# A graph layer with an expert layer: who asks for the expert weights, and in what order the last rows are finished

## The chip, the core and the metric

The kernel runs on one core of a Trainium2 chip. The engines are named as the profile names them: PE (matrix engine), DVE (vector engine), ACT (scalar engine), POOL (GpSimd) and SP (the engine that mostly issues DMAs). They run their own instruction streams in order and meet only at semaphores. The metric is the device time of one execution in microseconds (us); lower is better.

## The reference, cut to what matters

x has 3125 nodes of 256 numbers; 50000 edges (src, dst) are sorted by dst.

```python
feat = concat([xn[dst], xn[src] - xn[dst]])          # xn = layernorm(x)
msg  = relu(feat @ W1 + b1) @ W2 + b2                # graph layer
x    = x + segment_sum(msg, dst) / (deg + 1e-8)
xn   = layernorm(layernorm(x)) * gamma + beta
top_vals, top_idx = top_k(xn @ Wr + br, 2)           # 2 of 8 experts
w    = softmax(top_vals)
y    = sum over the two chosen e: w[e] * (gelu(xn @ fW1[e] + fb1[e]) @ fW2[e] + fb2[e])
out  = x + y
```

## The kernel before, in words

There are three stages. The **edge stage** gathers rows for 408 slots of edges and sums them per node. The **node stage** finishes the graph layer for 25 tiles of 128 nodes, normalises, and decides which two experts each node goes to. The **expert stage** takes 56 slots of up to 128 tokens of one expert each; POOL gathers a slot's rows from DRAM (`xm_rows`) and adds the results to the output with an indirect DMA.

The change lies in the node stage. For each tile t:

- ACT writes `bias_in` (line 1999) four tiles ahead, and POOL adds it into `x_all` (line 1970).
- For tiles 8 to 24, called late tiles here, PE transposes the sum (line 2039), ACT copies it out (line 1983), and PE multiplies it by W2 (line 2047) into one of four banks. The product for tile t may start only when DVE has emptied the bank of tile t - 4, so the fifth of these products waits for tile 8.
- DVE adds that to `x_all` (line 1759, `residual`), takes statistics (1764) and closes the variance (1768). POOL's addition for the tile must have come first.
- In groups of tiles listed in `ROOTS` (0, 3, 6, ... 21, 23, 25), ACT takes the square root (line 1988, `root`), and DVE inverts it and forms the shift (1773, 1778).
- ACT writes the normalised row tile `xt` (line 1993, `normalise`), which SP stores to `xm_rows` (line 1687). `xt` has four buffers: row t waits until the store of row t - 4 has landed.
- The choices are 16 small DVE steps (`decide`, lines 1787 to 1830), each waiting for the one before. They run once for tiles 0 to `PART` - 1, some steps in each round of the loop over tiles, and once for the rest at the end.

After the choices DVE raises `s_diff`. PE then counts (lines 2060, 2061), ACT takes the exponential (line 2024, which first loads an activation table), DVE forms the weights `tags`, scans the counts (line 1881), and places the tokens in slots with PE and ACT; the list of slots lets POOL gather the first tokens (line 1672).

SP's queue holds, in order: the store of `x_all` for tile t, the store of `xt` for tile t - 6, and after tiles 4, 8, 12, 16 and 20 the two loads of one expert's weights (`load_expert`, lines 1692 and 1693, 512 KB each). Experts 5 to 7 come behind all of these stores, and then biases and `tags`. POOL's other work in the stage is the constants (lines 1958 to 1962), put ahead of the addition of tile 4. Before this change POOL issues indirect DMAs only.

The order on ACT is written out: in round i a root is taken two rounds after its last tile, its rows become ready two rounds later, and up to two ready rows are normalised at the end of each round. So the root of the last two tiles stands behind the rows of rounds 25 and 26.

Of the kernel before, what the change touches and what calls it, by code (L numbers as in the profile page):

```python
# [28 lines left out]
P = 128  # L29
# [33 lines left out]
def ceil_div(a, b):  # L63
    return -(-a // b)
# [17 lines left out]
def build(nc, x, src, dst, g_w1, g_b1, g_w2, g_b2, gamma, beta, wr, br, f_w1, f_b1, f_w2, f_b2, out):  # L82
# [3 lines left out]
    NEXP = wr.shape[1]  # L86
    NT = ceil_div(N, P)
# [51 lines left out]
    with ctx:  # L139
        def sb(name, shape, dt=F32, stack=ctx):  # L140
            return stack.enter_context(nc.sbuf_tensor(name, shape, dt))

        def sem(name):
            return ctx.enter_context(nc.semaphore(name))
# [130 lines left out]
        fw1 = sb("fw1", [P, NEXP, KD, H])  # L275
        fw2 = sb("fw2", [P, NEXP, KH, D])
# [1356 lines left out]
        s_fw = sem("s_fw")  # L1633
# [41 lines left out]
        with nc.Block(no_gpsimd_drain=True) as block:  # L1675

            @block.sync
            def _(sp):
                XT_LAG = 6

                def store_x1(t):
                    sp.wait_ge(s_x1, t + 1)
                    sp.dma_start(out[t * P:(t + 1) * P, :], x_all[:, t, :]).then_inc(s_x1_st, 16)

                def store_xt(t):
                    sp.wait_ge(s_xt, t + 1)
                    sp.dma_start(xm_rows[t * P:(t + 1) * P, 0:D], xt[:, t % XT_RING, :]).then_inc(s_xt_st[t % XT_RING], 16)

                EARLY_EXPERTS = 5

                def load_expert(e):
                    sp.dma_start(fw1[:, e, :, :], f_w1[e].rearrange("(k p) h -> p k h", p=P)).then_inc(s_fw, 16)
                    sp.dma_start(fw2[:, e, :, :], f_w2[e].rearrange("(k p) d -> p k d", p=P)).then_inc(s_fw, 16)

                for t in range(NT):
                    store_x1(t)
                    if t >= XT_LAG:
                        store_xt(t - XT_LAG)
                    if t % 4 == 0 and 0 < t <= 4 * EARLY_EXPERTS:
                        load_expert(t // 4 - 1)  # L1700
                for t in range(NT - XT_LAG, NT):
                    store_xt(t)
                for e in range(EARLY_EXPERTS, NEXP):
                    load_expert(e)
                sp.dma_start(b1_rows[:], f_b1.rearrange("e (k p) -> (e k) p", p=P)).then_inc(s_bias, 16)
                for e in range(NEXP):
                    sp.dma_start(b2f[:, e, :], f_b2[e:e + 1, :].to_broadcast([P, D])).then_inc(s_bias, 16)
                for k in range(3):
                    sp.dma_start(out[(NT + k) * P:(NT + k + 1) * P, :], x_all[:, 0, :]).then_inc(s_x1_st, 16)
                sp.wait_ge(s_value, 1)  # L1710
                sp.dma_start(xm_rows.rearrange("(t p) d -> p t d", p=P)[:, :, D:], tags[:, :, :]).then_inc(s_tags, 16)
                sp.wait_ge(s_tags, 16)
                sp.wait_ge(s_x1_st, 16 * (NT + 3))
                for k in range(XT_RING):
                    sp.wait_ge(s_xt_st[k], 16 * len(range(k, NT, XT_RING)))
                sp.wait_ge(s_fw, 32 * NEXP)
                sp.wait_ge(s_bias, 16 * NEXP + 16)

            @block.vector
            def _(dve):  # L1720
# [30 lines left out]
                def residual(t):  # L1751
                    y = agg_all[:, t, :]
                    if t >= IN_LOOP:
                        y = late_bank[(t - IN_LOOP) % len(late_bank)]
                        dve.wait_ge(s_gnn, t - IN_LOOP + 1)
                        dve.scalar_tensor_tensor(out=logit[:, t, :], in0=y[:, D:D + NEXP], scalar=rdeg[:, t:t + 1],
                                                 in1=x_gain[:, t, :], op0=ALU.mult, op1=ALU.add).then_inc(s_logit, 1)
                    dve.wait_ge(s_res, t + 1)
                    dve.scalar_tensor_tensor(out=x_all[:, t, :], in0=y[:, 0:D], scalar=rdeg[:, t:t + 1],
                                             in1=x_all[:, t, :], op0=ALU.mult, op1=ALU.add).then_inc(s_x1, 1)  # L1760
# [9 lines left out]
                def invert(b):  # L1770
                    t0, t1 = ROOTS[b], ROOTS[b + 1]
                    dve.wait_ge(s_std2, t1)
                    dve.reciprocal(rstd2[:, t0:t1], std2[:, t0:t1]).then_inc(s_rstd, t1 - t0)
# [62 lines left out]
                then(dve.memset(earlier[:, 0:1, 0:1], 0.0))  # L1836
                LOGIT_STEPS = 5
                STEPS = LOGIT_STEPS + 11
                PART = 15
                for i in range(NT + 4):  # L1840
                    if i < NT:
                        residual(i)
                    for b in range(len(ROOTS) - 1):
                        if i == ROOTS[b + 1] + 3:
                            invert(b)
                    if 0 <= i - 1 < NT:
                        statistics(i - 1)
                    for b in range(len(ROOTS) - 1):
                        if i == ROOTS[b + 1] + 3:
                            negate(b)  # L1850
                    if 0 <= i - 2 < NT:
                        variance(i - 2)
                    if i > PART + 2:
                        for n in range(2 * (i - PART - 3), min(STEPS, 2 * (i - PART - 2))):
                            decide(n, 0, PART)
                for n in range(STEPS):
                    decide(n, PART, NT)
                now()
# [91 lines left out]

            @block.gpsimd
            def _(pool):
                def constants():
                    for v, pattern, base, up in ((eidx[:, :], [[P, MS]], 0, 0), (pair1[:, :, :], [[0, 2], [P, NT]], 1, 1),
                                                 (pad_row[:, :], [[0, MS3 // 3], [P, 3]], NT * P + 1, 1),
                                                 (turn_base[:, 0, :], [[16, MS3 // 3], [0, 3]], 0, 0),
                                                 (turn_base[:, 1, :], [[16, MS3 // 3], [0, 3]], 0, 0)):
                        pool.iota(v, pattern=pattern, base=base, channel_multiplier=up,
                                  allow_small_or_imprecise_dtypes=True).then_inc(s_eidx, 1)
                    pool.memset(same[:, :, :], 1.0).then_inc(s_eidx, 1)  # L1960
                    pool.wait_ge(s_eidx, 6)
                    pool.memset(same[:, :, 0:1], 0.0).then_inc(s_eidx, 1)

                pool.wait_ge(s_xback, 16 * NT)
                for t in range(NT + 1):
                    if t == CONST_AT:
                        constants()
                    if t < NT:
                        pool.wait_ge(s_bias_in, t + 1)
                        pool.tensor_tensor(x_all[:, t, :], x_all[:, t, :], bias_in[:, t % BIASES, :], ALU.add).then_inc(s_res, 1)  # L1970
                for k in range(XT_RING):
                    pool.wait_ge(s_xt_st[k], 16 * len(range(k, NT, XT_RING)))
                pool.wait_ge(s_tags, 16)
                pool.wait_ge(s_listed, 1)
                for i in range(FIRST_TOK):
                    gather_tok(pool, i)

            @block.scalar
            def _(actv):
# [10 lines left out]
                def normalise(t):  # L1990
                    actv.wait_ge(s_nmr2, t + 1)
                    wait_count(actv, s_xt_st[t % XT_RING], 16 * (t // XT_RING))
                    actv.activation(xt[:, t % XT_RING, :], x_all[:, t, :], ACT.Identity, bias=nmr2[:, t:t + 1],
                                    scale=rstd2[:, t:t + 1]).then_inc(s_xt, 1)
# [9 lines left out]
                ready = []  # L2004
                for t in range(BIASES):
                    bias(t)
                    if t < turned:
                        copy_aggT(t)
                for i in range(NT + 8):
                    for b in range(len(ROOTS) - 1):  # L2010
                        if i == ROOTS[b + 1] + 2:
                            root(b)
                        if i == ROOTS[b + 1] + 4:
                            ready += range(ROOTS[b], ROOTS[b + 1])
                    while turned < min(NT - IN_LOOP, max(min(len(late_bank) + 1, 4 * i // 5 + 2), i - 3)):
                        copy_aggT(turned)
                        turned += 1
                    bias(BIASES + i)
                    for t in ready[:2]:
                        normalise(t)  # L2020
                    del ready[:2]
                assert turned == NT - IN_LOOP and not ready
                actv.wait_ge(s_diff, 1)
                actv.activation(w_top[:, 1, :], top[:, 3, :], ACT.Exp).then_inc(s_wexp, 1)
# [252 lines left out]
```

## Time and profile before

| What | Value |
|---|---|
| Median of 3 runs | 896.62 us (893.15 to 898.15) |
| The profiled execution's own time | 892.7 us |
| Its span, first to last instruction | 891.0 us |
| PE busy in the span | 838.2 us (94%) |
| DVE, ACT, POOL busy | 642.1, 642.8, 578.1 us |
| Mean granted clock of PE | 0.992 of full speed |

The durations below come from the one profiled execution, in which the node stage lies at about 593 to 672 us of the span. "Releaser" is what ended an engine's idle time.

### The profile page before, as it was taken

The numbers are of one execution on the slowest core, as the hardware profiler recorded it, in microseconds if no ns is written. First come the engines' busy times: TensorE is split into PE (matmuls) and PEld (weight loads), VectorE is DVE, ScalarE is ACT, GpSimd is POOL, SyncE is SP. The second block draws the span as 40 slices with busy tenths as digits, with TensorE's granted clock in tenths as the row PEclk, the third lists the DMA queues.
The fourth block names the chain that finished last, engine by engine and source line by source line (L and its number), as shares of the span: only waits on it lengthen the run. The fifth ranks groups of instructions, "written<-read, shape, count | busy, mean of one in ns | idle before, by whom it ended". The sixth has DMA issues, their size and how long they took to land. (4 is left out here: it accounts for less than half of the span.)

```text
span 891.0 us, 16665 instructions
## 1 busy us (share of the span) xinstructions
PE 838.2 (94%) x4172; PEld 671.0 (75%) x4173; DVE 642.1 (72%) x1728; ACT 642.8 (72%) x1399; POOL 578.1 (65%) x591
## 2 busy tenths in 40 slices
PE   9988999999999989999989998889899999999997
PEld 5446888778887758767667666667688999999996
DVE  5947898889989877877878777766684445555553
ACT  4427888888998989988988898867664555555553
POOL 3227777777777777777777777725105677786865
PEclk9999999999999999999999999999999999999999
DMA  8447788778877788788777777828872344444444
GB/s 254 167 167 231 253 239 247 240 236 253 244 243 238 234 275 240 243 239 250 240 239 239 229 232 239 231 50 253 255 215 56 61 76 76 76 73 66 79 66 52
DMA packets 90975, 169.25 MB, mean 190 GB/s; under 512 B 17608, under 2 KB 56910, under 8 KB 90840
## 3 DMA queue, kind: packets, MB, share of 16 engines
q0 software_dynamic: 43696, 122.35, 49.9%
q1 hardware_dynamic: 46232, 44.79, 16.6%
q10 hardware_dynamic: 944, 0.92, 0.3%
q8 instruction: 43, 0.70, 0.3%
q14 instruction: 60, 0.49, 0.2%
HBM read 146.98 MB, written 21.43 MB: 189 GB/s over the span
## 5 line engine op out<-in xcount | busy, mean ns | idle before, releaser
L1034 POOL DMA_INDIRECT gath<-q_rows,idx_t x408 | 389.8, 955 | 136.8 <-issue 90.8
L1091 DVE SCALAR_TENSOR_TENSOR h_lo<-bank,h_hi 128x512 fp32r<-128x512 f32 x366 | 243.0, 683 | 56.3 <-ACT h_hi L1284 52.8
L1284 ACT ACTIVATE h_hi<-bank 128x512 fp32r<-128x512 f32 x366 | 215.8, 597 | 39.8 <-PE bank L1426 24.6
L1268 ACT ACTIVATE bank<-gath 128x512 f32<-128x512 f32 x366 | 219.8, 604 | 17.5 <-DMA gath<-q_rows,idx_t 10.3
L1425 PE MATMUL bank<-p_hi,ohT 128*128 x366 | 150.5, 411 | 25.7 <-ACT bank L1268 18.1
L1520 PE MATMUL agg_ps<-h_hi,oh 128*128 128x512 f32 x408 | 161.3, 395 | 2.7 <-DVE h_lo L1091 2.7
L1521 PE MATMUL agg_ps<-h_lo,oh 128*128 128x512 f32 x408 | 160.7, 394 | 0.0
L1426 PE MATMUL bank<-p_lo,ohT 128*128 x366 | 144.0, 393 | 0.0
L1425 PEld LDWEIGHTS bank<-p_hi,ohT 128*128 128x128 f32 x366 | 69.0, 188 | 67.1 <-issue 53.8
L2123 POOL DMA_INDIRECT out<-y_out,sca_i x56 | 92.2, 1646 | 41.1 <-issue 17.8
L2227 PE MATMUL bank<-tokT,fw_now 128*128 128x128 f32 x896 | 109.3, 275 | 0.8 <-ACT tokT L2183 0.8
L2193 ACT ACTIVATE actT<-bank,b1T 128x128 f32<-128x128 f32 x224 | 64.1, 367 | 61.4 <-PE bank L2227 61.4
L2239 PE MATMUL agg_ps<-fw,actT 128*128 x448 | 105.9, 380 | 0.2 <-issue 0.2
L2227 PEld LDWEIGHTS bank<-tokT,fw_now 128*128 128x128 f32 x896 | 104.5, 192 | 1.0 <-DVE fw_now L2146 1.0
L1672 POOL DMA_INDIRECT agg_all<-xm_rows,gat_i x56 | 59.0, 1053 | 62.9 <-DVEq L1928 37.1
L1077 DVE TENSOR_SCALAR oh<-iota_row,rel_t 128x128 fp32r<-128x128 f32 x408 | 91.9, 303 | 2.3 <-issue 2.3
L1520 PEld LDWEIGHTS agg_ps<-h_hi,oh 128*128 128x128 f32 x408 | 77.1, 189 | 21.1 <-issue 4.5
L2166 DVE TENSOR_TENSOR y_out<-agg_ps,b2f 128x256 f32<-128x256 f32 x56 | 23.8, 424 | 95.1 <-PE agg_ps L2239 78.5
L1521 PEld LDWEIGHTS agg_ps<-h_lo,oh 128*128 128x128 f32 x408 | 77.2, 189 | 14.6
L2239 PEld LDWEIGHTS agg_ps<-fw,actT 128*128 128x128 f32 x448 | 81.0, 191 | 9.1 <-issue 0.4
L1426 PEld LDWEIGHTS bank<-p_lo,ohT 128*128 128x128 f32 x366 | 69.1, 189 | 12.2
L2183 ACT ACTIVATE tokT<-bank,gain_T 128x128 f32<-128x128 f32 x112 | 45.0, 453 | 39.4 <-PE bank L2217 39.4
(305 smaller groups left out, 1106.0 us busy)
## 6 DMA issues: line engine op xcount, KB each, us to landing
rows_sb<-rel_blocks SPq DMA_DIRECT2D x102, 128.0 KB, 4.1
fw<-in_L_ffn_W SPq DMA_DIRECT2D x16, 512.0 KB, 5.3
gath<-q_rows,idx_t POOLq DMA_INDIRECT x408, 4.2
q_rows<-q_buf SPq DMA_DIRECT2D x25, 256.0 KB, 2.8
out<-x_all SPq DMA_DIRECT2D x28, 128.0 KB, 4.7
x_all<-in_x SPq DMA_DIRECT2D x25, 128.0 KB, 2.7
xm_rows<-xt SPq DMA_DIRECT2D x25, 128.0 KB, 3.9
x_all<-in_x SPq DMA_DIRECT2D x2, 640.0 KB, 10.8
```

Source lines behind the costliest of these rows:

```text
L1034: pool.indirect_dma_start(out=gath[:, j % RING, :], out_offset=None, in_=q_rows[:, :], in_offset=bass.IndirectOffsetOnAxis(ap=idx_t[:, j:j ...
L1077: ins = dve.tensor_scalar(oh[:, q % 4, k, :], iota_row[:], rel_t[:, bass.ds(local + k, 1)], None, ALU.is_equal)
L1091: dve.scalar_tensor_tensor(out=h_lo[:, j % LO_RING, :], in0=z_of(slot0, j), scalar=0.0, in1=h_hi[:, j % HI_RING, :].bitcast(F32), op0=ALU. ...
L1268: actv.activation(z_of(slot0, j), gath[:, j % RING, :], ACT.Copy).then_inc(s_seed, 1)
L1284: actv.activation(h_hi[:, j % HI_RING, :], z_of(slot0, j), ACT.Relu).then_inc(s_hi, 1)
L1425: pe.matmul(z, w, p_hi[:, tile, :], start=False, stop=True, skip_group_check=True)
L1426: pe.matmul(z, w, p_lo[:, tile, :], start=False, stop=True, skip_group_check=True).then_inc(s_exp, 1)
L1520: pe.matmul(agg_ps[:, par, :], w, h_hi[:, j % HI_RING, :], **more)
L1521: pe.matmul(agg_ps[:, par, :], w, h_lo[:, j % LO_RING, :], **more).then_inc(s_sum, 1)
L2123: pool.indirect_dma_start(out=out[:, :], out_offset=bass.IndirectOffsetOnAxis(ap=sca_i[:, i:i + 1], axis=0), in_=y_out[:, i % OUTS, :], in ...
L2227: ins = pe.matmul(bank[i % 2][:, h * P:(h + 1) * P], fw1_now[:, i % 2, k, h * P:(h + 1) * P], tokT[:, i % 2, k * P:(k + 1) * P], start=(k ...
L2239: ins = pe.matmul(agg_ps[:, i % 2, 0:D], actT[:, i % 2, k * P:(k + 1) * P], fw2[:, experts[i], k, :], start=(k == 0), stop=(k == KH - 1))
```

## The change

`PART` goes from 15 to 12 and the first part takes three steps a round instead of two. ACT normalises no rows in rounds 25 and 26, so the last root comes ahead of them, and the loop is one round longer. All weight loads leave SP's queue; POOL issues them, one expert (two DMAs) behind the additions of tiles 3, 7, 11, 15, 19 and 23, and experts 6 and 7 after the last addition.

```diff
 @block.sync
-                EARLY_EXPERTS = 5
-
-                def load_expert(e):
-                    sp.dma_start(fw1[:, e, :, :], f_w1[e].rearrange("(k p) h -> p k h", p=P)).then_inc(s_fw, 16)
-                    sp.dma_start(fw2[:, e, :, :], f_w2[e].rearrange("(k p) d -> p k d", p=P)).then_inc(s_fw, 16)
-
                 for t in range(NT):
                     store_x1(t)
                     if t >= XT_LAG:
                         store_xt(t - XT_LAG)
-                    if t % 4 == 0 and 0 < t <= 4 * EARLY_EXPERTS:
-                        load_expert(t // 4 - 1)
                 for t in range(NT - XT_LAG, NT):
                     store_xt(t)
-                for e in range(EARLY_EXPERTS, NEXP):
-                    load_expert(e)
...
 @block.vector
-                PART = 15
+                PART = 12
...
                     if i > PART + 2:
-                        for n in range(2 * (i - PART - 3), min(STEPS, 2 * (i - PART - 2))):
+                        for n in range(3 * (i - PART - 3), min(STEPS, 3 * (i - PART - 2))):
                             decide(n, 0, PART)
...
 @block.gpsimd
+                def load_expert(e):
+                    pool.dma_start(fw1[:, e, :, :], f_w1[e].rearrange("(k p) h -> p k h", p=P)).then_inc(s_fw, 16)
+                    pool.dma_start(fw2[:, e, :, :], f_w2[e].rearrange("(k p) d -> p k d", p=P)).then_inc(s_fw, 16)
...
                         pool.tensor_tensor(x_all[:, t, :], x_all[:, t, :], bias_in[:, t % BIASES, :], ALU.add).then_inc(s_res, 1)
+                        if t % 4 == 3:
+                            load_expert(t // 4)
+                for e in range(NT // 4, NEXP):
+                    load_expert(e)
...
 @block.scalar
-                for i in range(NT + 8):
+                for i in range(NT + 9):
...
                     bias(BIASES + i)
-                    for t in ready[:2]:
-                        normalise(t)
-                    del ready[:2]
+                    if i < NT or i > NT + 1:
+                        for t in ready[:2]:
+                            normalise(t)
+                        del ready[:2]
```

## Rows read from the trace of the kernel before

**Rows 1.** Chain of waits, 634 to 674 us: total us, times, longest.

```profile
ACT xt L1993 <- DMA xm_rows<-xt: 4.0, 3, 2.9
DVE rstd L1773 <- ACT std L1988: 3.7, 1, 3.7
```

**Rows 2.** Timeline of ACT: start, us, engine, line, operation, count, [idle before].

```profile
636.83 0.59 ACT L1993 ACTIVATE xt<-x_all,nmr,rstd 128x256 f32<-128x256 f32 x1
...
641.75 0.28 ACT L1988 ACTIVATE std<-mv,eps_col 128x2 f32<-128x2 f32 x1
642.78 2.22 ACT L1993 ACTIVATE xt<-x_all,nmr,rstd 128x256 f32<-128x256 f32 x4 [0.75 <-DMA xm_rows<-xt]
645.02 1.28 ACT L2024 ACT_TABLE_LOAD   x1
647.53 0.23 ACT L2024 ACTIVATE w_top<-top 128x25 f32<-128x25 f32 x1 [1.23 <-DVEq L1864]
```

**Rows 3.** Timeline of DVE, from the choices of the first part to the scan.

```profile
626.90 0.28 DVE L1796 TENSOR_TENSOR logit<-logit,rstd 128x120 f32<-128x120 f32 x1
...
635.38 0.21 DVE L1756 SCALAR_TENSOR_TENSOR logit<-agg_ps,rdeg,x_gain 128x8 f32<-128x8 f32 x1
...
638.24 0.17 DVE L1768 BATCH_NORM_AGGREGATE mv<-stats 128x2 f32<-128x6 f32 x1
...
642.51 0.17 DVE L1787 TENSOR_TENSOR top<-mv 128x10 f32<-128x10 f32 x1
...
643.26 0.24 DVE L1796 TENSOR_TENSOR logit<-logit,rstd 128x80 f32<-128x80 f32 x1
...
646.66 0.29 DVE L1830 TENSOR_TENSOR pick_e<-score,tags 128x80 f32<-128x80 f32 x1
...
649.37 0.99 DVE L1881 TENSOR_TENSOR_SCAN earlier<-bank,same 128x399 f32<-128x399 f32 x1 [0.61 <-PE bank L2060]
```

**Rows 4.** Timeline of PE: the fifth late product, the last, and the counting.

```profile
606.66 2.02 PE L2047 MATMUL agg_ps<-w_wide,aggT 128*128 128x264 f32 x8 [1.77 <-DVE x_all L1759]
...
632.93 1.95 PE L2047 MATMUL agg_ps<-w_wide,aggT 128*128 128x264 f32 x8
...
647.55 1.70 PE L2060 MATMUL bank<-pick_e,ones_mat 128*128 128x400 f32 x2 [5.40 <-DVEq L1864]
```

**Rows 5.** Timeline of POOL: an indirect gather, then bias additions early and late.

```profile
571.04 0.95 POOL L1034 DMA_INDIRECT gath<-q_rows,idx_t  x1 [0.30 <-issue]
...
597.05 1.60 POOL L1970 TENSOR_TENSOR x_all<-x_all,bias_in 128x256 f32<-128x256 f32 x2 [0.15 <-ACT bias_in L1999]
...
600.60 7.01 POOL L1970 TENSOR_TENSOR x_all<-x_all,bias_in 128x256 f32<-128x256 f32 x9
...
623.54 0.73 POOL L1970 TENSOR_TENSOR x_all<-x_all,bias_in 128x256 f32<-128x256 f32 x1 [1.49 <-ACT bias_in L1999]
```

**Rows 6.** Timeline of DVE: the residual of tile 8.

```profile
606.05 0.47 DVE L1759 SCALAR_TENSOR_TENSOR x_all<-agg_ps,rdeg,x_all 128x256 f32<-128x256 f32 x1
```

**Rows 7.** Groups by line, POOL: count, busy us, mean ns, idle before.

```profile
L1034 POOL DMA_INDIRECT gath<-q_rows,idx_t x408 | 389.8, 955 | 136.8 <-issue 90.8 <-ACT bank L1268 29.0 <-DMA q_rows<-q_buf 12.7
L2123 POOL DMA_INDIRECT out<-y_out,sca_i x56 | 92.2, 1646 | 41.1 <-issue 17.8 <-DMA out<-y_out,sca_i 11.1 <-DVE w_now L2151 9.3
```

**Rows 8.** Instructions on the weights, issued by SP: ns min/median/max.

```profile
L1692 SPq DMA_DIRECT2D fw<-in_L_ffn_W x8: 434/448/563, 602.7 to 647.5; - x8
L1693 SPq DMA_DIRECT2D fw<-in_L_ffn_W x8: 469/498/546, 603.2 to 648.1; - x8
```

**Rows 9.** Instructions on tile xt: its stores' time from issue to landing.

```profile
DMA to landing us min/median/max: 1.7/3.9/6.1
```

**Rows 10.** Stretches of 2 us: busy us by engine, granted PE clock, DMA share, GB/s.

```profile
646.00:648.00 2.00, 0.45 (x1) 0.45 (x2) 1.48 (x8) 0.76 (x3) 0.00 (x0) 0.81 0.58 154
648.00:650.00 2.00, 2.00 (x5) 1.01 (x4) 1.32 (x4) 1.26 (x2) 0.00 (x0) 0.50 1.04 356
650.00:652.00 2.00, 2.00 (x8) 1.41 (x8) 1.76 (x7) 0.00 (x0) 0.00 (x0) 0.83 1.06 399
```

## The prediction, made before the run

> **What bounds the kernel now.** The page says that PE is busy nearly throughout, but that is an average over three stages; the change touches only the node stage, so I read that stage alone, first by its waits. Near its end two waits belong together: ACT waits for stores of normalised rows to land, and DVE waits for ACT's square root [rows 1]. The timeline of ACT shows the order behind this: a row at 636.83, then rows that stand until stores land, and only then the last root at 641.75 [rows 2]. On DVE the last variance is closed from 638.24 to 638.41, the choices for the rest start at 642.51 and end at 646.95, and the scan starts at 649.37 [rows 3]. From the scan on, DVE, ACT and PE hand work to each other until the first tokens can be fetched, and no transfer releases them; so what moves the scan moves the end.
>
> Before that, PE sets the pace. Products of late tiles follow one another, and the last ends at 632.93 + 1.95 = 634.88 [rows 4]. There is one hole: the fifth product starts at 606.66 after 1.77 us of idle time, released by DVE's `x_all` [rows 4]; that is tile 8, whose residual DVE did at 606.05 [rows 6]. DVE gets there after a stretch in which POOL adds nine tiles (4 to 12) back to back in 7.01 us, 0.78 each [rows 5]. Later POOL is idle for 1.49 us ahead of an addition [rows 5]. So POOL has little room at the start of the stage and some later.
>
> **The change, part by part.**
>
> *The last root ahead of open rows.* After the last product ended at 634.88, DVE still ran the residual of tile 24 (from 635.38) and the last variance (638.24) with choices of the first part in between [rows 3]. With the new split and three steps a round these are done by round 20. Of the six steps removed from the last three rounds, the first two delayed the residual by 635.38 - 634.95 = 0.43 (0.07 taken for the hand-over), and four more took some 0.25 each (between the two row sizes below), 1.0. The variance would then start at 636.8 and end at 637.0. The root can follow 0.1 later. From root to choices the rows show 642.51 - 641.75 = 0.76 [rows 2, 3], so choices start at 637.86, 4.65 earlier. The rest is now 13 tiles, not 10: the same step takes 0.24 on 80 elements and 0.28 on 120 [rows 3], so 104 elements cost 0.024 more, 0.4 over 16 steps. The choices alone would bring 4.65 - 0.4 = 4.25.
>
> *What is late next.* Seven rows, 18 to 24, now stand behind that root on ACT, and the exponential's table load stands behind them. Row 18 ends at about 638.1. Row 22 needs row 18's store landed, 1.7, 3.9 or 6.1 after its issue [rows 9]. Then come three rows (2.22 / 4 = 0.55 each, 1.6), the table load 1.28 and the exponential 0.23 [rows 2], and four small DVE steps, about 1.1 with hand-over (647.53 + 0.23 to the 649.37 - 0.61 at which DVE began to wait [rows 2, 3]). The scan comes at 638.1 + L + 4.2 = 642.3 + L, but not before 649.37 - 4.25 = 645.1. With the median L of 3.9 it is 646.2, a gain of 3.2; with 1.7 it is 4.25; with 6.1 it is 1.0. I take 3.2. SP has no weight loads to issue here any more, 0.95 per expert by the medians 0.448 and 0.498 [rows 8]; `tags` goes out earlier, which nobody waits for.
>
> *Weights asked for by POOL.* Two DMAs stand behind the additions of tiles 3 and 7, so ahead of those of tiles 4 and 8. Call what one expert takes on POOL X. No row shows a plain DMA on POOL. From below, if its cost does not depend on the number of pieces, it is an indirect gather's 0.955 plus the 0.30 between issues [rows 5, 7]: 1.25 each, X = 2.5. From above, if it goes with the pieces: a gather has 128 of them, fw1's load 256 and fw2's 512, so 6 x 0.955 + 0.6 = 6.3. The scatter that also reads its target takes 1.646 [rows 7]; if its extra 0.69 is the price of 128 more pieces, X = 1.65 + 3.03 + 0.6 = 5.3. SP's rows grow little, 0.448 to 0.498, for twice the pieces [rows 8]. Were POOL as quick as SP, X would be 0.95 + 0.6 = 1.55. I take 3.0, nearest to the gather, the same engine's row, and keep 1.55 and 6.3 for the range.
>
> The Trainium skill ("DMA: Bandwidth & Descriptors", section on the anatomy of one DMA on the gpsimd path) calls descriptor generation small and says that many descriptors can be emitted before the extra cost shows. By it X would be the 2.5 of the lower end and the sum 1.0 better; no run here shows it. The same page's section on the issuing engine by pattern gives simple loads to Sync, which speaks against this part.
>
> What X does: tile 8's addition ended at 600.60 + 5 x 0.78 = 604.5 [rows 5]; it comes 2X later, 604.5 + 2X. Tile 8's residual was at 606.05, so 1.55 is free. DVE's own chain of tiles 4 to 8 shifts by X at least. PE's fifth product, and all after it, is late by D = the larger of X and 2X - 1.5. At X = 3.0, D = 4.5. The later asks fit in POOL's gaps: four rounds of PE pace leave some 6 us idle against X, and the additions run ahead of the residuals. Only the ask behind tile 23 has less, about 3.3 until tile 24's residual (the gap of 1.49 and some 1.8 by which that addition was early); above that it adds X - 3.3. Experts 6 and 7 are asked for while POOL has nothing else to do.
>
> *The clock.* PE's hole grows from 1.77 to 1.77 + 4.5 = 6.3. Where PE idled for 5.40 before the counting [rows 4], the granted clock then read 0.81, 0.50 and 0.83 in three stretches of 2 us [rows 10], 0.50 being the 1.2 GHz level: 2 x (0.19 + 0.50 + 0.17) = 1.7 us lost. After the hole of 1.77 the page's clock slices show no such fall. I add 1.7, because PE sets the pace there.
>
> *Sum:* 4.5 + 1.7 - 3.2 = +3.0. The profiled execution's own time 892.7 becomes 895.7. That execution is 0.4% under the median of 896.62; on the median the forecast is 899.6. One half per cent, 4.5 us, is about what a measurement of this kernel can tell from no change.
>
> **Rivals.**
>
> *Each piece is paid for on POOL.* X = 5.3 gives D = 9.1, 2.0 more behind tile 23, 1.7 of clock, less 3.2: +9.6, 906. X = 6.3 gives 11.1 + 3.0 + 1.7 - 3.2 = +12.6, 909. It decides against the change from X = 3.5 on: 5.5 + 0.2 + 1.7 - 3.2 = 4.2. For it speaks the dearer scatter; against it SP's small growth with pieces.
>
> *POOL's asks are cheap.* X = 1.55: D = 1.6, a hole of 3.4 with no certain fall of clock, gain 3.2 to 4.25: -1.6 to -2.7, about 894.5. For it speaks the emptier POOL later in the stage; against it that every DMA on POOL in the rows took twice what SP's take. More than the 4.25 of the choices cannot come of it, so a clear gain is hardly open.
>
> *The wait moves to the exponential.* Stores land at 6.1 because POOL's last three experts fill the DMA engines just then: gain 1.0, sum 4.5 + 1.7 - 1.0 = +5.2, 901.8. Against it: loads in another queue no longer stand ahead of the stores in SP's.
>
> **How the numbers follow.** Chances: forecast (X from 2 to 3.5, within 0.5%) 0.47; pieces paid for 0.33; cheap asks 0.13; wait moved 0.07. Cheap asks are mostly within 0.5% (0.08) and seldom clear (0.05). The moved wait is nearly all slower (0.06, 0.01 within). So faster 0.05, same 0.56, slower 0.39. The range reaches from a gain of 3 (893.5) to the dear asks at 910, which leaves out about one in ten on either side, spread of runs included; the forecast's own range is 896 to 904.
>
> **What would show it.** POOL's two new instructions per expert, at 1.2 us each (right) or near 2 and 3 (first rival). The idle time ahead of PE's fifth late product, 6.3 us released by `x_all`, and a granted clock near 0.5 behind it. The last late product ending near 641. The last root within 0.2 us of the last variance. ACT's wait for a store ahead of row 22, and the exponential that starts after its table load, not after `s_diff`. The prediction is wrong if the last product still ends by 637 (POOL's asks cost nothing there), or if POOL holds PE past 645.

## The result, and the profile after

The changed kernel takes 912.5 us (median of 8 runs, 910.52 to 913.04) against 897.57 (8 runs, 893.15 to 898.9): the ratio is 1.0172 [1.0153, 1.0191]. It is 1.7% slower, and the time lies above the range. The forecast was 899.6, no change within half a per cent, with a range from 893.5 to 910; a slower kernel had a chance of 0.39.

The span grew from 891.0 to 908.6 us, by 17.6. To place it, I count times from the node stage's first transposes, which begin at 593.66 before and at 594.41 after; so 0.75 us is older than the stage. Each number of this table is a start (for the last late product, its end) less that origin. "Placing" is the 100 matmuls of line 2067 (2068 before) that sort the tokens into slots; "list" is the finished list of slots (`gat_i`); "weights" is DVE's first copy of expert weights, with which the expert stage begins.

| Marker, us after the stage's first transposes | before | after | later |
|---|---|---|---|
| last late product ends | 41.22 | 44.63 | 3.41 |
| second choices start | 48.85 | 48.82 | -0.03 |
| counting starts | 53.89 | 54.30 | 0.41 |
| scan starts | 55.71 | 62.28 | 6.57 |
| placing starts | 64.18 | 68.82 | 4.64 |
| list | 75.48 | 90.44 | 14.96 |
| weights | 79.87 | 96.82 | 16.95 |

With the 0.75 that makes 17.7, against the span's 17.6. Two steps carry it: from counting to scan (6.16), and from placing to list (10.3).

**The first step** shows in the waits between 592 and 692 us of the changed kernel (engine, tile and line, releaser, total us, times, longest).

```profile
ACT xt L1991 <- DMA xm_rows<-xt: 9.7, 4, 2.8
DVE top L1856 <- ACT w_top L2023: 6.9, 1, 6.9
PE bank L2067 <- DVE agg_all L1909: 5.6, 1, 5.6
PE agg_ps L2046 <- DVE x_all L1749: 3.5, 1, 3.5
```

ACT waits 9.7 us for stores of rows where it waited 4.0 [rows 1], and DVE waits 6.9 us for the exponential, a wait that did not exist. The same on ACT's timeline, after:

```profile
640.94 0.60 ACT L1991 ACTIVATE xt<-x_all,nmr,rstd 128x256 f32<-128x256 f32 x1 [2.77 <-DMA xm_rows<-xt]
641.45 0.28 ACT L1986 ACTIVATE std<-mv,eps_col 128x2 f32<-128x2 f32 x1
642.45 0.30 ACT L1986 ACTIVATE std<-mv,eps_col 128x2 f32<-128x2 f32 x1 [0.72 <-DVE mv L1758]
644.44 0.60 ACT L1991 ACTIVATE xt<-x_all,nmr,rstd 128x256 f32<-128x256 f32 x1 [1.69 <-DMA xm_rows<-xt]
647.68 0.60 ACT L1991 ACTIVATE xt<-x_all,nmr,rstd 128x256 f32<-128x256 f32 x1 [2.64 <-DMA xm_rows<-xt]
650.87 3.06 ACT L1991 ACTIVATE xt<-x_all,nmr,rstd 128x256 f32<-128x256 f32 x5 [2.58 <-DMA xm_rows<-xt]
653.94 1.28 ACT L2023 ACT_TABLE_LOAD   x1
655.24 0.22 ACT L2023 ACTIVATE w_top<-top 128x25 f32<-128x25 f32 x1
```

The eight rows listed are rows 17 to 24. The last root (642.45) follows the last variance (642.18) as planned; but three of the rows behind it (18, 19 and 20) wait for stores, and the exponential, which stands behind all of them, comes at 655.24. DVE was ready for it at 655.50 - 6.89 = 648.61; DVE's timeline after:

```profile
643.23 0.17 DVE L1777 TENSOR_TENSOR top<-mv 128x13 f32<-128x13 f32 x1
...
648.14 0.18 DVE L1849 TENSOR_TENSOR top<-top 128x25 f32<-128x25 f32 x1
...
655.50 0.18 DVE L1856 TENSOR_SCALAR top<-w_top 128x25 f32<-128x25 f32 x1 [6.89 <-ACT w_top L2023]
...
656.69 0.99 DVE L1871 TENSOR_TENSOR_SCAN earlier<-bank,same 128x399 f32<-128x399 f32 x1 [0.22 <-DVE tags L1862]
```

Why the stores are late is seen in three views of the kernel after: POOL's timeline, the instructions on tile `xt`, and one window of 10 us (us, then busy us of PE, PEld, DVE, ACT and POOL, granted PE clock, DMA share, GB/s).

```profile
635.04 0.72 POOL L1944 DMA_DIRECT2D fw<-in_L_ffn_W  x1
...
637.27 0.72 POOL L1944 DMA_DIRECT2D fw<-in_L_ffn_W  x1
...
639.46 0.77 POOL L1945 DMA_DIRECT2D fw<-in_L_ffn_W  x1
```

```profile
DMA to landing us min/median/max: 1.7/3.9/11.2
```

```profile
640.00:650.00 10.00, 7.62 (x33) 5.74 (x32) 6.16 (x29) 2.29 (x5) 0.22 (x1) 1.00 1.03 392
```

POOL asks for experts 5, 6 and 7 from 635.0 to 640.2, 1 MB each. The DMA engines are then full for 10 us at 392 GB/s, and a store of a row lands up to 11.2 us after its issue, where 6.1 had been the most [rows 9].

**The second step** is PE's. PE's timeline, after. The products of line 395 are PE's own filler: an identity times itself, to be busy while it waits; how many stands in a tuple `AWAKE` (line 37), 32 of them behind the counting.

```profile
594.41 1.07 PE L2038 MATMUL bank<-ident,agg_all 128*128 128x128 f32 x8 [0.50 <-PEq L995]
...
609.16 2.66 PE L2046 MATMUL agg_ps<-w_wide,aggT 128*128 128x264 f32 x8 [3.52 <-DVE x_all L1749]
...
637.10 1.94 PE L2046 MATMUL agg_ps<-w_wide,aggT 128*128 128x264 f32 x8
...
648.71 0.94 PE L2059 MATMUL bank<-pick_e,ones_mat 128*128 128x400 f32 x2 [2.38 <-DVEq L1854]
...
649.85 7.74 PE L395 MATMUL deg_ps<-ident_r 128*128 128x512 f32 x32
663.23 21.58 PE L2067 MATMUL bank<-agg_all 128*128 128x56 f32 x100 [5.64 <-DVE agg_all L1909]
684.59 5.46 PE L395 MATMUL deg_ps<-ident_r 128*128 128x512 f32 x14
```

The same lines of the kernel before, which the rows ahead of the prediction do not have:

```profile
649.79 8.21 PE L395 MATMUL deg_ps<-ident_r 128*128 128x512 f32 x32
657.84 11.27 PE L2068 MATMUL bank<-agg_all 128*128 128x56 f32 x100
668.92 3.44 PE L395 MATMUL deg_ps<-ident_r 128*128 128x512 f32 x14
```

Before, the filler ran right up to the placing. After, the scan is late, the filler ends at 657.6, and PE idles for 5.64 us. The same 100 matmuls then take 21.58 us for 11.27, and the filler behind them 5.46 for 3.44. Windows after, in the early products and in the placing:

```profile
610.00:612.00 2.00, 2.00 (x8) 1.52 (x7) 2.00 (x10) 0.49 (x2) 2.00 (x3) 0.60 0.94 299
612.00:614.00 2.00, 2.00 (x8) 1.69 (x7) 1.10 (x5) 1.29 (x3) 1.64 (x3) 0.55 1.16 338
...
664.00:666.00 2.00, 2.00 (x11) 2.00 (x11) 1.72 (x4) 2.00 (x10) 0.00 (x0) 0.50 0.00 0
...
682.00:684.00 2.00, 2.00 (x12) 2.00 (x11) 0.00 (x0) 0.00 (x0) 0.00 (x0) 0.50 0.00 0
```

The whole placing ran at a granted clock of 0.50, the 1.2 GHz level, with PE recorded as busy in every stretch and the DMA engines nearly empty. In the kernel before PE also idled, for 5.40 us, but ahead of the counting, and the filler behind it had the clock back before the placing [rows 4, 10].

**What POOL pays** for its asks, by its groups of lines (us, mean ns | idle before):

```profile
L1945 POOL DMA_DIRECT2D fw<-in_L_ffn_W x8 | 6.2, 774 | 0.0
L1944 POOL DMA_DIRECT2D fw<-in_L_ffn_W x8 | 5.8, 727 | 0.0
```

One expert takes 0.73 + 0.77 = 1.5 us, which hardly grows with the number of pieces.

### The profile page after: what moved, and what is told of

Read it like the earlier page. It is cut to its first block and busy times, and to the rows that moved or that the text cites. A ratio compares the mean times of both kernels' runs of the same rounds, so it can differ in the third digit from the quotient of the medians.

```text
span 908.6 us, 16665 instructions
## 1 busy us (share of the span) xinstructions
PE 850.2 (94%) x4172; PEld 683.4 (75%) x4173; DVE 644.4 (71%) x1728; ACT 644.3 (71%) x1399; POOL 590.2 (65%) x607
```

## Experiments

Two theories stood against each other. By the first, POOL's asks cost: they delay the early tiles and crowd the stores. By the second, the new order of ACT is at fault whoever asks for weights. Both lead through the late exponential to PE's idle time, and a third question was how much of the loss is that clock alone. Ratios are to the kernel before on the same chip. Unless said otherwise, a diff is against the changed kernel. The profiled executions of `e1_order_only`, `e2_pool_only`, `e5_hold` and `e8_order_awake` entered the stage with PE at its lower level (first transposes about 1.9 us instead of 1.06), so their early markers are up to 1.3 us late. The markers, in us after the stage's first transposes:

| Kernel | ratio [95%] | last product | counting | scan | placing takes | list | weights | longest landing of a row |
|---|---|---|---|---|---|---|---|---|
| after | 1.0172 [1.0153, 1.0191] | 44.63 | 54.30 | 62.28 | 21.58 | 90.44 | 96.82 | 11.2 |
| e1_order_only | 1.0102 [1.0064, 1.0140] | 42.41 | 51.03 | 55.27 | 20.75 | 82.66 | 89.13 | 5.9 |
| e2_pool_only | 1.0089 [1.0055, 1.0124] | 44.65 | 62.66 | 64.48 | 11.27 | 84.41 | 88.80 | 10.9 |
| e3_awake | 1.0054 [1.0034, 1.0074] | 44.63 | 54.28 | 62.35 | 11.27 | 80.68 | 85.07 | 11.0 |
| e4_ring8 | 1.0114 [1.0076, 1.0153] | 44.63 | 53.24 | 59.80 | 21.18 | 87.56 | 93.53 | 11.3 |
| e5_hold | 0.9981 [0.9959, 1.0003] | 44.65 | 53.27 | 54.88 | 11.30 | 73.33 | 77.72 | 6.9 |
| e6_late_hold | 0.9998 [0.9978, 1.0019] | 41.21 | 49.84 | 51.51 | 11.27 | 71.26 | 76.22 | 4.9 |
| e7_exp_first | 0.9969 [0.9949, 0.9989] | 41.20 | 49.82 | 51.25 | 11.27 | 71.23 | 76.77 | 5.8 |
| e8_order_awake | 0.9962 [0.9937, 0.9987] | 42.51 | 51.14 | 56.28 | 11.52 | 74.45 | 78.85 | 6.6 |
| e9_pool_exp_first | 0.9992 [0.9968, 1.0016] | 44.63 | 54.28 | 55.72 | 11.27 | 75.69 | 80.09 | 11.1 |
| v0_exp_awake31 | 0.9941 [0.9915, 0.9968] | 41.20 | 49.81 | 51.24 | 11.27 | 69.64 | 75.47 | 5.9 |
| v1_early_loads | 0.9993 [0.9971, 1.0016] | 48.26 | 56.88 | 58.31 | 11.27 | 76.68 | 81.07 | 6.8 |

### The two halves by themselves

`e1_order_only` has the new choices and the new order on ACT, and SP still asks for the weights. `e2_pool_only` is the reverse.

```diff
# e1_order_only, against the kernel before
-                PART = 15
+                PART = 12
-                        for n in range(2 * (i - PART - 3), min(STEPS, 2 * (i - PART - 2))):
+                        for n in range(3 * (i - PART - 3), min(STEPS, 3 * (i - PART - 2))):
-                for i in range(NT + 8):
+                for i in range(NT + 9):
+                    if i < NT or i > NT + 1:
```

> The kernel before with PART 12, three steps a round and the last root ahead of open rows; SP still asks for the weights. Theory 'stores' (the weights that POOL asks for make the stores of normalised rows land late; the rows stand on ACT ahead of the exponential; PE then idles and places tokens at the lower clock): the stores land as before, the scan comes 2 to 4 us earlier than the 649.4 of before, no fall of clock at the placing; 893 to 896 us, ratio 0.996 to 0.999. Rival 'order' (seven rows ahead of the exponential are the loss, whoever asks for weights): the exponential still 5 us or more behind the choices and the placing near 21 us; 905 us or more, ratio above 1.008.

```diff
# e2_pool_only: weights on POOL, the old split and the old order on ACT
-                PART = 12
+                PART = 15
-                    if i < NT or i > NT + 1:
```

> The changed kernel with PART 15, two steps a round and the old order on ACT; POOL still asks for the weights. Theory 'stores': rows ahead of the last root wait for late stores, so the root and the choices come about 6 us later than before; the counting follows the choices, the stay-awake products reach the placing, so the clock fall of 10 us need not come; 902 to 906 us, ratio 1.005 to 1.010. Rival 'order': only the hole in PE's products is left, about 2.6 us; 899 to 900.5 us, ratio 1.002 to 1.004.

Each half alone costs about one per cent, 1.0102 and 1.0089, by different ways. On PE's timeline of `e1_order_only`:

```profile
652.28 7.74 PE L395 MATMUL deg_ps<-ident_r 128*128 128x512 f32 x32
661.99 20.75 PE L2069 MATMUL bank<-agg_all 128*128 128x56 f32 x100 [1.97 <-DVE agg_all L1919]
```

Its scan is not later than before (55.27 for 55.71), so the reorder as such does no harm to DVE. But the counting comes 2.9 us sooner, the filler with it, and DVE still waits 3.16 us for the exponential; so PE idles 1.97 us ahead of the placing, and the placing takes 20.75 us. The first theory had expected 893 to 896 us here, which did not come; the rival's slow placing came, but with a wait of 3.16 us and not of 5 us or more. In `e2_pool_only` the old order stands behind the late stores. ACT's timeline and PE's:

```profile
654.79 0.60 ACT L1991 ACTIVATE xt<-x_all,nmr,rstd 128x256 f32<-128x256 f32 x1 [2.26 <-DMA xm_rows<-xt]
655.29 0.28 ACT L1986 ACTIVATE std<-mv,eps_col 128x2 f32<-128x2 f32 x1
```

```profile
661.11 1.70 PE L2058 MATMUL bank<-pick_e,ones_mat 128*128 128x400 f32 x2 [10.73 <-DVEq L1854]
```

There the last root is what the stores hold up (56.84 after the stage's start for 48.09 before), the counting is 8.8 us late, and the filler behind it runs into the placing, which keeps its 11.27 us. Its 905.93 us lie where the first theory had them. So the early root does protect the choices from POOL's crowd of loads; it hands the wait to the exponential.

### The clock of the placing

```diff
-AWAKE = (32, 32, 14, 6)
+AWAKE = (32, 60, 14, 6)      # e3_awake; 41 in e8_order_awake, on top of e1_order_only
```

> The changed kernel with 60 stay-awake products on PE behind the counting, not 32, some 6.7 us more, so that PE does not idle ahead of the placing. If the lower clock behind that idle time costs the second half of the loss: the placing near 11.3 us again, the idle time of 5.6 gone, 8 to 10 us less than the changed kernel; 902 to 905 us, ratio 1.006 to 1.009. If the placing is slow for another reason (ACT or DVE late): no change, 910 to 913.

> e1_order_only with 41 stay-awake products behind the counting instead of 32, some 2.2 us more. If the loss of e1_order_only is the clock alone, which falls because PE idles 2 us ahead of the placing: the placing near 11.3 us instead of 20.8, and 896 to 899 us, ratio 0.998 to 1.001. If the order loses by itself: 905 us or more.

PE's timeline of `e3_awake`, and a window in its placing:

```profile
652.72 14.11 PE L395 MATMUL deg_ps<-ident_r 128*128 128x512 f32 x60
666.67 11.27 PE L2067 MATMUL bank<-agg_all 128*128 128x56 f32 x100
```

```profile
668.00:670.00 2.00, 2.00 (x21) 2.00 (x19) 2.00 (x5) 2.00 (x10) 0.00 (x0) 1.00 0.02 0
```

28 idle products more, which compute nothing that is used, take the median from 912.5 to 901.46: about 11 of the 15 us. Everything up to the scan is unchanged (62.35 for 62.28). In `e8_order_awake` nine products more turn 1.0102 into 0.9962. With PE kept busy the reorder alone is a small gain. What is left in `e3_awake`, 1.0054, is the late scan (its list is 5.2 us later than before).

### Why the stores are late

`e4_ring8` gives `xt` eight buffers for four, so that a row waits for the store of eight tiles back. To make room, four semaphores share a count with others.

```diff
-XT_RING = 4
+XT_RING = 8
```

> The changed kernel with eight buffers for normalised rows, not four, so that rows 18 to 24 wait for stores of rows 10 to 16, long landed (some semaphores are shared to make room). Theory 'stores': no wait of ACT for a store near the end, the last root about 1.5 us earlier, the exponential right behind the choices, the scan near 650, no clock fall at the placing; what is left is the early hole; 896 to 900 us, ratio 0.999 to 1.003. Rival 'order': the seven rows and the table load still keep the exponential 5 us behind the choices; 906 us or more.

`e5_hold` leaves four buffers and has POOL ask for experts 5 to 7 only when all rows have landed.

```diff
-                        if t % 4 == 3:
-                            load_expert(t // 4)
-                for e in range(NT // 4, NEXP):
-                    load_expert(e)
+                        if t % 4 == 3 and t >= 3 and (t - 3) // 4 < 5:
+                            load_expert((t - 3) // 4)
                 for k in range(XT_RING):
                     pool.wait_ge(s_xt_st[k], 16 * len(range(k, NT, XT_RING)))
+                for e in range(5, NEXP):
+                    load_expert(e)
```

> The changed kernel, but POOL asks for experts 5 to 7 only behind its wait for all stores of normalised rows. Theory 'burst' (the three experts that POOL asks for within 5 us fill the DMA engines, so that each row's store lands 9 to 11 us after its issue): the longest landing of a row's store falls from 11.2 to 6 us or less, ACT waits 2 us in all instead of 9.7, the exponential follows the choices within 1.5 us. The placing then starts within 1 us of the end of the stay-awake products, on either side: 898 to 901 us if the clock holds, 906 to 909 if it falls. Rival 'row order' (seven rows behind the last root are late by themselves): landing times fall but the exponential is still 4 us or more behind the choices.

Buffers help little: ACT still waits 6.0 us in `e4_ring8`, for the stores of rows 14 to 16, which the expectation took for long landed; they land 7.1 to 11.3 us after their issue. The 896 to 900 us of the first theory did not come (908.82). ACT's last rows:

```profile
651.41 0.60 ACT L1986 ACTIVATE xt<-x_all,nmr,rstd 128x256 f32<-128x256 f32 x1 [2.84 <-DMA xm_rows<-xt]
654.59 0.60 ACT L1986 ACTIVATE xt<-x_all,nmr,rstd 128x256 f32<-128x256 f32 x1 [2.58 <-DMA xm_rows<-xt]
```

Holding the loads helps entirely: 0.9981. The window from 640 to 650 us of `e5_hold`, and its stores:

```profile
640.00:650.00 10.00, 10.00 (x46) 8.32 (x45) 7.88 (x37) 6.54 (x15) 0.73 (x1) 1.00 0.64 211
```

```profile
DMA to landing us min/median/max: 1.7/2.4/6.9
```

ACT waits 1.0 us instead of 9.7, DVE waits 0.53 for the exponential, the scan is at 54.88, and PE has no gap with the 32 products it had. Only the time of six DMAs was changed, and the loss is gone; so it hangs on what POOL asks for between 635 and 640 us. The 3.4 us of the late products are still there (44.65), made good by the early root.

### PE's late start

`e6_late_hold` has POOL ask first behind tile 11 instead of tile 3, for three experts, and for the other five behind the rows. It has 38 filler products.

```diff
+                        if t % 4 == 3 and t >= 11 and (t - 11) // 4 < 3:
+                            load_expert((t - 11) // 4)
...
+                for e in range(3, NEXP):
+                    load_expert(e)
```

> As e5_hold, but POOL's first ask stands behind the addition of tile 11 (experts 0 to 2 behind tiles 11, 15, 19, the rest behind the landed rows), and 38 stay-awake products behind the counting. If POOL's asks ahead of tiles 4 and 8 make PE's hole: the fifth late product 13.0 us after the stage's first transposes as before, not 14.8, no clock fall behind it, the last product ends 41.2 after, not 44.6. With the placing at full clock: 894 to 898 us, ratio 0.996 to 1.001. If the hole has another cause: 44 and 898 to 901.

The last product is back at 41.21, that of before: the 3.4 us came from the asks ahead of tiles 4 and 8, as the prediction had it. The list is ready 4.2 us sooner than before, and yet the total is unchanged (0.9998). POOL's timeline says where much of that went:

```profile
669.93 1.05 POOL L1672 DMA_INDIRECT agg_all<-xm_rows,gat_i  x1 [16.62 <-DMA xm_rows<-tags]
```

POOL's first gather waits until 669.93 for the store of `tags`, issued at 650.74, and so comes only 1.4 us sooner than before (75.20 after the stage's first transposes, for 76.60). Five experts are loading just then. The prediction said of `tags` that nobody waits for it; here POOL's first gather does.

### The exponential ahead of the rows

`e7_exp_first` is `e1_order_only` with the exponential between two rows instead of behind all, and `tags` stored ahead of experts 5 to 7; 38 filler products. `e9_pool_exp_first` is the changed kernel, POOL's crowd of loads and all, with the exponential ahead of the rows, and 38 products.

```diff
# scalar, e7_exp_first (NT + 2 in e9_pool_exp_first)
+                    if i == NT + 3:
+                        actv.wait_ge(s_diff, 1)
+                        actv.activation(w_top[:, 1, :], top[:, 3, :], ACT.Exp).then_inc(s_wexp, 1)
                     if i < NT or i > NT + 1:
                         for t in ready[:2]:
...
-                actv.wait_ge(s_diff, 1)
-                actv.activation(w_top[:, 1, :], top[:, 3, :], ACT.Exp).then_inc(s_wexp, 1)
# sync, e7_exp_first only: behind the last store_xt
+                sp.wait_ge(s_value, 1)
+                sp.dma_start(xm_rows.rearrange("(t p) d -> p t d", p=P)[:, :, D:], tags[:, :, :]).then_inc(s_tags, 16)
                 for e in range(EARLY_EXPERTS, NEXP):
                     load_expert(e)
```

> e1_order_only (SP asks for the weights) with the exponential taken off the rows: ACT takes it after rows 18 and 19, ahead of rows 20 to 24; SP stores the tags ahead of the loads of experts 5 to 7; 38 stay-awake products. If the exponential behind the rows is what eats the gain of the early root: DVE waits under 0.5 us for it, the scan 2.5 us ahead of that of before, counted from the stage's first transposes, placing at full clock; 893.5 to 896 us, ratio 0.995 to 0.998. If the rows that are now later hold the first gathers: same or slower than before, 897 us or more.

> The changed kernel, POOL's asks and their burst kept, with the exponential right behind the last root, ahead of rows 18 to 24, and 38 stay-awake products. If the burst costs time only through the exponential that stands behind the rows: DVE waits under 0.5 us for it, the scan 56 to 56.5 us after the stage's first transposes, placing at full clock, the first weight copy near 80.5 after (79.9 before, 96.8 in the changed kernel); 896 to 899 us, ratio 0.999 to 1.003. If the late rows cost time elsewhere too (the slots' copies on ACT, the first gathers): the first weight copy at 84 or later, 901 us or more.

`e9_pool_exp_first` is the closest test of the mechanism: its stores land as late as ever (second line below), but the exponential no longer waits for them.

```profile
648.36 0.22 ACT L2019 ACTIVATE w_top<-top 128x25 f32<-128x25 f32 x1 [4.65 <-DVEq L1854]
```

```profile
DMA to landing us min/median/max: 1.8/3.7/11.1
```

The scan is at 55.72, the list at 75.69 (before: 75.48), the ratio 0.9992. So most of what the crowd of loads costs, it costs by the exponential's lateness and what follows on PE. It has a smaller part ahead of that: here too the last roots stand behind a row that waits 2.73 us, and the counting starts at 54.28, for 53.27 in `e5_hold`. In the ratios (0.9992 and 0.9981) that does not show. (With the scan at 55.72 the 38 products just cover PE's wait; that 32 would nearly do is only argued.) `e7_exp_first` has neither the crowd nor the late start, and gains: 0.9969 [0.9949, 0.9989].

### A version that beats both

`v0_exp_awake31` is `e7_exp_first` with 31 filler products, so that they end as the placing can begin. `v1_early_loads` moves weights and biases to the stage's beginning on SP's queue, to clear the end.

```diff
# v0_exp_awake31, on e7_exp_first
-AWAKE = (32, 38, 14, 6)
+AWAKE = (32, 31, 14, 6)
# v1_early_loads, on v0_exp_awake31 (sync)
+                for e in range(NEXP - EARLY_EXPERTS):
+                    load_expert(e)
+                sp.dma_start(b1_rows[:], ...)          # and the eight b2f loads
                 for t in range(NT):
...
-                        load_expert(t // 4 - 1)
+                        load_expert(NEXP - EARLY_EXPERTS + t // 4 - 1)
```

> e7_exp_first with 31 stay-awake products instead of 38. In e7 the products ended 2 us after the tokens could have been placed. If they set the start: placing 58.2 us after the first transposes, not 59.9, at full clock, and SP's last loads and stores then hold the end of the stage, so the first weight copy hardly moves: 76 to 76.8 us; 892 to 894.5 us, ratio 0.994 to 0.998. If PE idles again: the placing near 21 us and 903 us or more.

> As v0, and SP asks for experts 0 to 2 and the biases at the start of the stage, when the DMA engines idle, experts 3 to 7 behind tiles 4 to 20, and stores the padding rows right behind tile 0, so that nothing but rows and tags is left at the end of its queue. If SP's tail holds the end of the stage: the first weight copy 74 to 75 us after the first transposes (79.9 before), 890 to 893 us, ratio 0.992 to 0.996. If the early loads slow the stores of rows or the first tiles: no better than v0.

`v0_exp_awake31` takes 890.97 us against 897.39: 0.9941 [0.9915, 0.9968], the lowest ratio of all, though its interval overlaps those of `e7_exp_first` and `e8_order_awake`. PE's timeline shows the filler ending where the placing starts, at the full clock:

```profile
645.80 7.55 PE L395 MATMUL deg_ps<-ident_r 128*128 128x512 f32 x31
653.19 11.27 PE L2070 MATMUL bank<-agg_all 128*128 128x56 f32 x100
```

`v1_early_loads` is a miss (0.9993). The loads at the start meet the first stores there. ACT's and PE's timelines:

```profile
618.91 0.60 ACT L1994 ACTIVATE xt<-x_all,nmr,rstd 128x256 f32<-128x256 f32 x1 [5.40 <-DMA xm_rows<-xt]
```

```profile
620.23 3.89 PE L2050 MATMUL bank<-w_wide,aggT 128*128 128x264 f32 x8 [3.79 <-ACT aggT L1984]
```

ACT waits 5.40 us, in row 4, for the store of row 0, which was issued 3.5 us after that row was ready (at 612.0) and landed 6.8 us later. The copy behind row 4 on ACT is late, PE idles 3.79 us and goes on at half speed (3.89 us for a product of 1.95). The last product is 7 us late. Again a row's awaited store is late beside a burst of loads, at another place.

## Why the prediction was wrong, step by step

**POOL's price X: mis-sized.** 3.0 was taken; it is 1.5, at my lower bound of 1.55. A plain DMA is cheaper on POOL than the gather it was likened to (0.73 and 0.77 us for 0.955 [rows 7]), and twice the pieces cost 6% more. The first rival, pieces paid for, is out. The Trainium skill ("DMA: Bandwidth & Descriptors", the section on the anatomy of one DMA on the gpsimd path) was right on this: the pieces hardly show in the issue. With the smaller X, D, the delay of the late products, was forecast at 4.5 and is 1.75.

**D and the clock: right in kind.** With X = 1.5 the rule D = the larger of X and 2X - 1.5 gives 1.5; the fifth late product starts 14.75 after the stage's first transposes, for 13.0 [rows 4], 1.75 later. Its hole is 3.52 us (3.4 in the rival of cheap asks). That rival left the clock open; it fell: 0.60 and 0.55 in two stretches of 2 us, 2 x (0.40 + 0.45) = 1.7. So 1.75 + 1.7 = 3.45 of a measured 3.41. `e6_late_hold` takes the early asks away and the 3.4 with them.

**The early root: right, less a wait.** 4.65 earlier less 3.41 should have brought the choices 1.24 earlier; they came 0.03 earlier, because the two last roots still stood behind row 17, which waited 2.77 us for a store. In `e7_exp_first`, where neither is in the way, the choices start at 44.30, 4.55 earlier. The larger rest was priced at 0.4 and cost 0.44 (choices to counting: 5.48 for 5.04).

**The exponential behind the rows: the step that failed first.** The prediction let rows 19 to 21 follow row 18 without a wait and charged a single wait, that of row 22 for the store of row 18, at the stores' median L of 3.9. In the changed kernel row 22 hardly waits. Rows 17 to 20 do, 9.7 us in all, for the stores of rows 13 to 16, which were issued from 635.7 to 639.6, beside POOL's last asks. Row 20 starts at 650.87, when row 16's store has landed (639.6 + 11.2), and the scan comes 5.8 us later. Of these four stores: who waited for them (us, times), and how long they took to land:

```profile
ACT xt L1991: 9.7, 4
DMA to landing us min/median/max: 5.2/8.3/11.2
```

The same of four stores of the kernel before, those of rows 15 to 18, issued from 634.8 to 638.2 just behind SP's asks for the fifth expert (633.2 and 633.7):

```profile
ACT xt L1993: 4.0, 3
DMA to landing us min/median/max: 5.2/5.4/5.6
```

So even before, the stores that the last rows wait for were not at the median; the three issued from 630.6 to 632.9, ahead of those asks, had landed within 2.1 us. And in `e1_order_only`, where POOL asks for nothing, rows 19 to 21 wait 3.7 us in all and row 22 not at all. The sum 642.3 + L with L = 11.2 and the 3.4 of late products gives 642.3 + 11.2 + 3.4 - 649.37 = +7.5 for a scan that was 6.57 late; as it charges the wrong store, that it comes so near is luck. Where the stores of the last rows land in about 2 us, in `e5_hold`, row 22 does wait for row 18 (0.98 us), and the scan is 0.83 earlier than before, as the choices' 4.25 - 3.41 = 0.84 has it.

L was taken from the stores before although the change itself moves the loads that the stores compete with. The rival that said so got 0.07, on the argument that loads in another queue do not stand ahead of SP's stores. They need not stand ahead: `e5_hold` shows that loads in POOL's queue, asked for in the wrong 5 us, delay SP's stores more than loads in SP's own queue did, where experts 5 to 7 came behind the stores. In this I also priced SP's relief, 0.95 per expert, and not what that order had done: it had held 3 MB back. The Trainium skill ("DMA: Bandwidth & Descriptors", the section on queues, rings and completion order) has each DMA engine take turns between the queues that have work. No run here shows the turns; beside 3 MB in another queue a store of 128 KB landed 11.2 us after its issue.

**What was not priced: PE behind the scan.** The prediction let the end move with the scan, one for one. It read the clock only ahead of the counting. The filler is a fixed number of products that starts with the counting, and the tokens come with the scan. Where PE waited for the tokens, the placing began 6.54 us after the scan (6.55 in `e4_ring8`, 6.61 in `e1_order_only`). Before, it began 8.47 after, so the filler held it, some 1.9 us by an estimate from these, and an earlier scan would have brought nothing unless the counting, with which the filler starts, moved too. I did not ask what happens if the two drift apart. After, the scan comes 7.98 us behind the counting, for 1.82, and the filler, at full clock from the counting on, ends 8.88 behind it, for 10.45; 7.98 + 6.54 - 8.88 = 5.64, PE's idle time. `e3_awake` shows the price, about 11 us of 15. It is also why `e1_order_only` loses: PE idles not only when the scan is late, but also when the counting is early and the scan is not.

**The rivals' sum.** The moved wait, with POOL's last three experts filling the DMA engines, was the right mechanism with a wrong price, 5.2 us: it measured 6.57 to the scan and 10.4 more behind it.

What stays open: whether the late stores lose their time to the DMA engines or to memory. The window after shows 392 GB/s and the DMA engines full, and no run separates the two. Nor did any run have SP ask for experts 5 to 7 at the times at which POOL did, so what the other queue adds to the earlier time is not shown.

## What to carry to other kernels

When loads move to another queue, the old queue's order was also a schedule: ask what it held back, and what small, awaited transfers are in flight when the loads now start. When one of two engines that meet gets earlier or later, look at the filler that keeps PE's clock up between them; a gap of 1.97 us ahead of the placing cost 9.5 us there (20.75 for 11.27). A long wait on an in-order engine is best made short for the one instruction that others wait for: putting the exponential ahead of rows that nobody needed yet undid the loss with the late stores still in place (and six filler products more).

## What the runs showed of the hardware

- The clock stayed at 0.50 through all 100 matmuls of the placing, 21.58 us, after 5.64 us of idle time. After 1.97 us (`e1_order_only`) the placing began at full clock: its first stretch of 2 us read 0.73, all later ones 0.50, and it took 20.75 us. In the kernel before, where the filler came first after the idle time, the clock had risen within that filler [rows 10]; in the changed kernel, too, it rose in the filler behind the placing (0.50, 0.50 and 0.78 from 684 to 690 us). The Trainium skill ("TensorE: Matmul & The Clock Gate", the section on what is actually happening) says that activity releases the throttle. The filler bears that out; 20 us of placing in which the trace counts PE as fully busy did not release it, and no run shows what sets the two apart.
- Idle times of 1.97 us (`e1_order_only`), 2.24 us (before the fifth product in `e2_pool_only` and `e5_hold`) and 3.52 us (after) were followed by a fall of the clock; those of 1.77 us before the fifth product [rows 4], 2.38 us ahead of the counting (after) and 0.81 us in `e8_order_awake` were not. So the length of the gap alone does not tell.
- A plain DMA takes POOL 0.73 us with 256 pieces and 0.77 with 512, less than an indirect gather's 0.955 with 128.
- 3 MB asked for within 5 us on POOL's queue took the longest landing of a 128 KB store on SP's queue from 6.1 to 11.2 us. Beside the 5 MB of `e6_late_hold`, the 50 KB of `tags` landed 18.9 us after their issue.
